# One inverse root per unit, a ring of four for the rotated rows, and a new order of all engines, in an eight-core attention and FFN kernel

## The chip, the cores and the metric

The kernel runs on the eight cores of one Trainium2 chip. Each core does the same program on its own two of sixteen sequences; no core talks to another. The metric is the device time of the slowest core, in microseconds (us). The profile below is that of the slowest core.

## What is computed

The input is 16 sequences of 256 tokens with 128 features. The reference is a causal self-attention with one head of 16 dimensions (1 in the sketch), and then six layers of local attention and a gated FFN (2). The six layers take nearly all the time.

```python
x = x + attention(layernorm(x))                       # 1: small, once
y = layernorm(x)
for i in range(6):                                    # 2
    q, k, v = split(shift_tokens(y) @ Wqkv[i])        # 16 heads of 64
    q, k = l2norm(q) * q_scale, l2norm(k) * k_scale
    q, k = rotary(q), rotary(k)                       # with cos, sin and a scale by position
    y = local_attention(q, k, v) @ Wo[i] + y          # windows of 32, each with the one before
    a, gate = split(norm(shift_tokens(y)) @ W1[i] + b1)
    y = (a * gelu(gate)) @ W2[i] + b2 + y
x = x + y
```

## The kernel before, in words

**Units and passes.** The work of the six layers is cut into units of 128 tokens. A core has two sequences of two tiles each, so four units (`NT`) per layer and 24 (`UNITS`) in all. Unit `u` of a layer needs the rows that unit `u - 4` left. Each unit does its attention in two passes of eight heads (`CPU = 2`); pass `n = 2u` is the first and `n = 2u + 1` the second. `s` is 0 for q and 1 for k.

**A pass, by engine.** TensorE projects q, k and v, each in three matmuls of 512 columns (`project_high` has two, `project_low` the third). ScalarE squares q and k out of PSUM (`square`). VectorE sums the squares by head (`norms`), and multiplies the projections by the cosine table (`rotate_cos`, into `rotated`) and by the sine table with the halves of a head swapped (`rotate_sin`, into `turned`). The next projection into the same bank has to wait until both products are done. VectorE works out the inverse root of the sums in nine dependent steps (`root`, by a bit trick and two refinements in `inverse_root`). POOL adds the two products in place (`add`) and multiplies them by the root (`norm`). TensorE turns the rows (`transposes`), ScalarE copies them out of PSUM (`queries`, `keys`), and TensorE makes the scores with the mask added by a matmul (`scores`). The softmax is `softmax_top` and `softmax_centre` on VectorE, `exponents` on ScalarE, `softmax_total` on VectorE and `scale` on POOL. `probs_transposed`, `probs_out`, `attend` and `outputs` follow on TensorE and ScalarE in turn. The two passes end in `out_projection`.

**The FFN of a unit.** `add_attention` makes the residual on VectorE. `centred_rows` (TensorE), `ffn_squares` (ScalarE) and `variance` (VectorE) lead to one more column for the inverse root: the second pass's root carries the variance of two units before as a 17th column. `scaled_rows` (ScalarE), `rows_back` (TensorE) and `normalise` (VectorE) make the normalised rows; `hidden` has three chunks, each followed by `gelu` on ScalarE and `gate` on VectorE; `ffn_out` and `add_ffn` end the unit. `split_later_rows` splits the new rows into a high and a low part for the projections of the unit four later.

**Roots today.** Each pass has its own root of 16 columns, or 17 with a variance, so a unit runs two chains of nine steps on VectorE. `root_step` counts them by pass, and POOL's `norm` waits for the chain of its own pass:

```python
                wait(pool, root_step[n % CPU], ROOT * (n // CPU + 1))
```

**Rings.** `rotated`, `turned` and `squares` have two slots by pass, so the cosine product of pass `n` waits for the transposes of pass `n - 2`.

**Order.** Each engine has a list of its own, written out by hand: a loop over `i`, in which `for u in at(i, lag)` runs a step for unit `i - lag` when there is such a unit. Lags count on one engine's list alone; between engines only semaphores order the work. An engine works its list strictly in turn. SP issues the loads of the next layer's weights and, for each pass, the copies that spread `vring`.

Of the kernel before, what the change touches and what calls it, by code (L numbers as in the profile page):

```python
# [19 lines left out]
ALU = mybir.AluOpType  # L20
# [30 lines left out]
ROOT = 9  # L51

# [69 lines left out]
def build(nc, a, out):  # L122
    with ExitStack() as ctx:
# [31 lines left out]
        root_y = sb("root_y", [128, 2, 2 * HPC + 1])  # L155
        root_t = sb("root_t", [128, 2, 2 * HPC + 1])
# [35 lines left out]
        for r, room in enumerate(rooms):  # L192
# [13 lines left out]
            q_done k_done v_done sq_q sq_k rot_q rot_k add_q add_k ssq_q ssq_k var_in norm_q norm_k qt_done kt_done  # L206
# [8 lines left out]
        root_step = [sem(f"root_step{h}") for h in range(CPU)]  # L215
# [7 lines left out]
        def chunk_cols(c):  # L223

            first = (c % 3) * INNER + (c // 3) * COLS
            return slice(first, first + COLS)

# [67 lines left out]
        def _(pe):  # L295
# [77 lines left out]
            def transposes(n, s):  # L373

                wait(pe, W.norm_k if s else W.norm_q, n + 1)
                if s == 0:
                    wait(pe, W.pt_out, 2 * turns["p"])
                    turns["q"] += 1
# [5 lines left out]
                for hp in range(PAIRS):  # L384
                    ins = transpose(bank[:, 128 * hp:128 * hp + 128],  # L385
                                    rotated[:, n % 2, s, 128 * hp:128 * hp + 128], ident[:])
# [23 lines left out]
            def probs_transposed(n):  # L410
                wait(pe, W.scaled, n + 1)
                wait(pe, W.qbd_out, 2 * turns["q"])
# [96 lines left out]
            for i in range(UNITS + 12):  # L509
                for u in at(i, 7):  # L510
                    probs_transposed(CPU * u)
                for u in at(i, 6):
                    project_low(CPU * u + 1, 1)
                    transposes(CPU * u, 1)
                for u in at(i, 8):
                    centred_rows(u)
                for u in at(i, 6):
                    project_high(CPU * u, 2)
                    project_low(CPU * u, 2)
                    transposes(CPU * u, 0)  # L520
                for u in at(i, 7):
                    attend(CPU * u)
                for u in at(i, 6):
                    project_high(CPU * u + 1, 2)
                    project_low(CPU * u + 1, 2)
                for u in at(i, 5):
                    project_high(CPU * u, 0)
                    project_high(CPU * u, 1)
                for u in at(i, 7):
                    probs_transposed(CPU * u + 1)  # L530
                for u in at(i, 6):
                    scores(CPU * u)
                for u in at(i, 5):
                    project_low(CPU * u, 0)
# [664 lines left out]
```

## Time and profile before

| | |
|---|---|
| median of three runs | 493.66 us (493.45 to 494.09) |
| the profiled execution | 494.23 us |
| its span, slowest core | 492.3 us |
| spans of the eight cores | 488.2 to 492.3 us |
| TensorE granted clock, mean of the slowest core | 0.989 |
| TensorE busy | 439.9 us, 89% |
| VectorE busy | 434.7 us, 88% |
| ScalarE busy | 401.9 us, 82% |
| POOL busy | 327.7 us, 67% |

PE is TensorE, PEld its weight load, DVE VectorE, ACT ScalarE, POOL GpSimd. A row of the timeline has the start of an instruction, or of several alike, from the span's start, how long it took, the engine, the line, what it writes and reads, and how many there were. Instructions of one engine overlap by their latency, so the time that one costs is the distance between two starts. A bracket at the end has the idle time before the row and what ended it.

### The profile page before, as it was taken

Reading aid. Unit: us, or ns where it says so; the run is one execution under the profiler, and the core shown is the slowest. Engines: PE = TensorE matmul, PEld = TensorE weight load, DVE = VectorE, ACT = ScalarE, POOL = GpSimd, SP = SyncE. Lnnn points to the kernel's source line nnn. Section 1 sums busy time; section 2 is a strip of 40 time slices with the busy share of each in tenths; the row PEclk is TensorE's granted clock in tenths of the full one; section 3 lists DMA queues with packets and bytes.
Section 4 is the critical chain, followed back from the end, with each engine's and each line's share of the span. In section 5 each row is a group of like instructions: output and inputs, shape, how many; then the busy total and the mean of one; then the engine's idle time right before and its main releaser. Section 6 shows DMA issues by size and latency. Waiting matters only on the chain.

```text
span 492.3 us, 14388 instructions; the slowest of 8 cores (488.2 to 492.3 us)
## 1 busy us (share of the span) xinstructions
PE 439.9 (89%) x5025; PEld 361.6 (73%) x5072; DVE 434.7 (88%) x1240; ACT 401.9 (82%) x790; POOL 327.7 (67%) x298
## 2 busy tenths in 40 slices
PE   0857798999999999999999999999999999999975
PEld 0445476887887787878788878788788778878873
DVE  4478999999999999999999999999999999999744
ACT  2543787988989989999989999889899988889851
POOL 3537777768768778688686786885877866666400
PEclk9999899999999999999999999999999999999988
DMA  7504011063001071101161101251100410110100
GB/s 207 159 1 151 21 46 34 3 186 114 22 24 35 23 234 48 37 10 33 45 214 45 45 2 32 79 197 30 44 18 18 130 32 5 44 33 3 51 7 11
DMA packets 19746, 30.46 MB, mean 62 GB/s; under 512 B 2142, under 2 KB 12380, under 8 KB 18908
## 3 DMA queue, kind: packets, MB, share of 16 engines
q1 hardware_dynamic: 19532, 27.97, 18.6%
q10 hardware_dynamic: 144, 1.57, 1.0%
q8 instruction: 42, 0.69, 0.6%
q14 instruction: 28, 0.23, 0.2%
HBM read 18.26 MB, written 0.26 MB: 38 GB/s over the span
## 4 chain that ended last, share of the span: by engine, by line
PE 33%; DVE 29%; POOL 17%; issue 13%; ACT 6%; DMA 1%; DVEq 1%; ACTq 0%; POOLq 0%
POOL rotated L1121 10%; POOL rotated L1109 6%; PE bank L404 6%; PE bank L434 6%; PE bank L363 4%; DVE turned L692 4%; DVE ssq L697 4%; PE bank L385 3%; PE bank L364 3%; PE bank L370 3%; DVE rotated L680 3%; DVE total L750 3%; ACT squares L941 2%; PE bank L416 2%; DVE hid L777 2%
## 5 line engine op out<-in xcount | busy, mean ns | idle before, releaser
L1121 POOL TENSOR_TENSOR rotated<-rotated,root_y 128x512 f32<-128x512 f32 x96 | 99.3, 1045 | 105.1 <-DVE root_y L594 101.6
L1109 POOL TENSOR_TENSOR rotated<-rotated,turned 128x512 f32<-128x512 f32 x96 | 123.0, 1281 | 0.5
L941 ACT ACTIVATE squares<-bank 128x512 f32<-128x512 f32 x96 | 56.7, 594 | 25.7 <-PE bank L370 25.6
L363 PE MATMUL bank<-w_lo,xs_hi 128*128 128x512 f32 x144 | 67.1, 466 | 5.9 <-DVE rotated L680 4.3
L680 DVE TENSOR_TENSOR rotated<-bank,tab 128x512 f32<-128x512 f32 x96 | 65.6, 683 | 1.3 <-ACT squares L941 0.6
L385 PE MATMUL bank<-ident,rotated 128*128 128x128 f32 x384 | 59.8, 282 | 7.1 <-POOL rotated L1121 7.0
L872 ACT ACTIVATE pt<-bank 64x512 f32<-64x512 f32 x96 | 56.8, 592 | 11.2 <-PE bank L416 8.8
L692 DVE TENSOR_TENSOR turned<-bank,tab 128x512 f32<-128x512 f32 x96 | 63.3, 680 | 0.5 <-ACT squares L941 0.5
L697 DVE TENSOR_REDUCE ssq<-squares 128x8 f32<-128x512 f32 x96 | 62.9, 677 | 0.0
L404 PE MATMUL bank<-k_t,qbd 128*64 128x64 f32 (+1 forms) x1536 | 55.3, 225 | 8.5 <-issue 2.9
L434 PEld LDWEIGHTS bank<-pt,vring 128*64 128x64 f32 x1536 | 51.0, 137 | 14.2 <-issue 11.8
L385 PEld LDWEIGHTS bank<-ident,rotated 128*128 128x128 f32 x384 | 43.3, 142 | 22.9 <-POOL rotated L1121 19.9
L872 ACT ACTIVATE qbd<-bank 64x512 f32<-64x512 f32 x96 | 56.6, 590 | 4.0 <-PE bank L385 0.8
L1113 POOL TENSOR_TENSOR probs<-probs,total 128x512 f32<-128x512 f32 x48 | 50.1, 1044 | 14.0 <-DVE total L753 14.0
L434 PE MATMUL bank<-pt,vring 128*64 128x64 f32 x1536 | 57.6, 226 | 2.0 <-ACT pt L872 2.0
L404 PEld LDWEIGHTS bank<-k_t,qbd 128*64 128x64 f32 x1536 | 48.7, 138 | 14.1 <-issue 14.1
L370 PE MATMUL bank<-w_hi,xs_lo 128*128 128x512 f32 x144 | 58.8, 435 | 0.0
L364 PE MATMUL bank<-w_hi,xs_hi 128*128 128x512 f32 x144 | 58.7, 408 | 0.0
L480 PE MATMUL bank<-f_n,w 128*128 128x128 f32 (+1 forms) x288 | 50.1, 302 | 4.5 <-DVE f_n L770 1.0
L1083 POOL TENSOR_TENSOR w_lo<-raw,w_hi 128x512 fp32r<-128x512 f32 x36 | 45.1, 1273 | 13.3 <-DVE vring L610 8.1
L446 PE MATMUL bank<-ot,wo 128*128 128x128 f32 x384 | 51.5, 278 | 0.0
L446 PEld LDWEIGHTS bank<-ot,wo 128*128 128x128 f32 x384 | 49.2, 194 | 1.9
(113 smaller groups left out, 851.7 us busy)
## 6 DMA issues: line engine op xcount, KB each, us to landing
vring<-vring SPq DMA_DIRECT2D x48, 192.0 KB, 2.4
raw<-in_wqkv SPq DMA_DIRECT2D x5, 1536.0 KB, 7.9
wo<-in_wo SPq DMA_DIRECT2D x6, 512.0 KB, 5.6
w<-in_w SPq DMA_DIRECT2D x6, 341.0 KB
raw<-in_wqkv ACTq DMA_DIRECT2D x1, 1536.0 KB, 12.0
vring<-vring SPq DMA_DIRECT2D x24, 64.0 KB, 2.3
qks<-in_qks SPq DMA_DIRECT2D x6, 128.0 KB, 2.9
w<-in_w SPq DMA_DIRECT2D x6, 128.0 KB
```

The costliest lines, as they stand in the source:

```text
L363: mm(dst[:], xh, w_lo[:, buf, cols], start=True, stop=False)
L370: mm((p_q, p_k, p_v)[which][:], xs_lo[:, u % NT, :], w_hi[:, u // NT % 2, chunk_cols(hh * 3 + which)], start=False, stop=True).then_inc((W ...
L385: ins = transpose(bank[:, 128 * hp:128 * hp + 128], rotated[:, n % 2, s, 128 * hp:128 * hp + 128], ident[:])
L404: ins = mm(p_s[64 * p:64 * p + 64, at + skip:at + 2 * WIN], qbd[:, n % 2, hp, w, :, :].rearrange("p e t -> p (e t)"), k_t[:, slot, hp, WIN ...
L434: ins = mm(o[:, :, j, :], vring[:, n % RING_V, j, 128 * hp + DH * k:128 * hp + DH * k + DH], pt[:, n % 2, 2 * quad + j, p, :, WIN * k:WIN ...
L446: ins = mm(p_f[:, 0:TILE], wo[:, layer % 2, PAIRS * hh + k, :], ot[:, (CPU * u + hh) % RING_V, k, :], start=(hh == 0 and k == 0), stop=(hh ...
L680: v.tensor_tensor(rotated[:, n % 2, s, :].rearrange("p (h d) -> p h d", h=HPC), src, cos, ALU.mult).then_inc((W.rot_q, W.rot_k)[s], 1)
L692: v.tensor_tensor(turned[:, n % 2, s, :].rearrange("p (h x f) -> p h x f", h=HPC, x=2), swapped, sin, ALU.mult).then_inc((W.rot_q, W.rot_k ...
L697: v.tensor_reduce(ssq[:, n % 2, HPC * s:HPC * s + HPC], squares[:, n % 2, s, :].rearrange("p (h d) -> p h d", h=HPC), AX.X, ALU.add).then_ ...
L872: return A(dst, src, ACT.Copy)
L1109: gp.tensor_tensor(x, x, turned[:, n % 2, s, :], ALU.add).then_inc((W.add_q, W.add_k)[s], 1)
L1121: gp.tensor_tensor(x, x, root_y[:, n % 2, HPC * s:HPC * s + HPC].unsqueeze(2).to_broadcast([128, HPC, DH]), ALU.mult).then_inc((W.norm_q, ...
```

## The change

Three things are changed.

1. One inverse root per unit. The sums of both passes lie side by side in 32 columns (`SUMS`), with the variance of two units before (`LATER`) as the 33rd, in two slots by unit. One chain of nine steps takes the place of two, on one semaphore `root_step`. `norm` of either pass waits for it, and so the first pass's norm now waits for the sums of the second.
2. `rotated` has four slots (`RING_V`) and not two. The cosine product of pass `n` waits for the transposes of pass `n - 4`.
3. The lists of all four engines are placed anew, with other lags. Two waits on the shared bank `p_a` become two-sided: `transposes` of q and `probs_transposed` each wait for `queries` and for `probs_out`.

```diff
+SUMS = 2 * HPC * CPU
+LATER = 2
-        rotated = sb("rotated", [128, 2, 2, COLS])
+        rotated = sb("rotated", [128, RING_V, 2, COLS])
-        ssq = sb("ssq", [128, 2, 2 * HPC + 1])
+        ssq = sb("ssq", [128, 2, SUMS + 1])
...
-                wait(dve, W.qt_done if s == 0 else W.kt_done, n - 1)
+                wait(dve, W.qt_done if s == 0 else W.kt_done, n - RING_V + 1)
...
+            def root(u, first, last):
+                w = u - LATER
+                cols = slice(0 if u < UNITS else SUMS, SUMS + (1 if w >= 0 else 0))
+                s, y, t = ssq[:, u % 2, cols], root_y[:, u % 2, cols], root_t[:, u % 2, cols]
                 for k in range(first, last):
+                    wait(dve, W.root_step, ROOT * u + k)
+                    if k == 0 and u < UNITS:
+                        wait(dve, W.ssq_q, CPU * u + CPU)
+                        wait(dve, W.ssq_k, CPU * u + CPU)
...
-                wait(pool, root_step[n % CPU], ROOT * (n // CPU + 1))
+                wait(pool, W.root_step, ROOT * (n // CPU + 1))
```

The new lists, each step with its lag in brackets, u.0 and u.1 for the two passes:

```
TensorE: project q u.1 (5), finish (9), transposes q u.0 (6), out_projection 0 (7), hidden 1 (8),
  attend u.1 (7), transposes q u.1 (6), scores u.0 (6), hidden 0 (8), transposes k u.1 (6), hidden 2 (8),
  out_projection 1 (7), ffn_out (8), scores u.1 (6), centred_rows (7), project_high k, q u.0 (4),
  probs_transposed u.0 (6), project v u.0 (4), project_low q, k u.0 (4), attend u.0 (6), rows_back (7),
  transposes k u.0 (5), project v u.1 (4), probs_transposed u.1 (6), project k u.1 (4)
VectorE: norms q, rotate_cos q u.1 (4), top, centre u.0 (5), gate 0, 2 (7), finish (8), add_attention (6),
  add_ffn (7), total u.0 (5), top, centre u.1 (5), variance (6), root step 0 (4), split_later_rows (3),
  root steps 1 to 8 (4), total u.1 (5), rotate_sin k u.0 (3), normalise (6), rotate_cos q, rotate_cos k,
  rotate_sin q, norms q, norms k u.0 (3), rotate_cos k, norms k, rotate_sin q, rotate_sin k u.1 (3), gate 1 (6)
ScalarE: scaled_rows (8), square q u.0, values u.0 (5), outputs u.0 (7), keys u.0 (6), probs_out u.1 (7),
  square k, square q u.1 (5), queries u.0 (6), gelu 1 (8), values u.1 (5), outputs u.1 (7), queries u.1 (6),
  gelu 0 (8), keys u.1 (6), gelu 2 (8), exponents u.0 (6), split_later_rows (4), split_next_weights (5),
  ffn_squares (7), exponents u.1, probs_out u.0 (6), square k u.0 (4)
POOL: add q u.0 (1), norm k u.1 (2), add k u.0, add k u.1 (1), split_next_weights, scale u.0 (2),
  norm k u.0 (1), scale u.1 (2), later_tables (-2), norm q u.0, add q u.1, norm q u.1 (1)
```

## Rows read from the trace of the kernel before

**Rows 1.** The page, busy time of each engine over the span.

```profile
PE 439.9 (89%) x5025; PEld 361.6 (73%) x5072; DVE 434.7 (88%) x1240; ACT 401.9 (82%) x790; POOL 327.7 (67%) x298
```

**Rows 2.** Timeline of VectorE, within one period of the steady part.

```profile
255.16 0.73 DVE L786 SCALAR_TENSOR_TENSOR X<-bank,vecs,Y 64x128 f32<-64x128 f32 x2
...
260.57 0.28 DVE L714 TENSOR_SCALAR ssq<-ssq 128x16 f32<-128x16 f32 x1
...
262.73 0.69 DVE L737 TENSOR_REDUCE top<-bank 128x8 f32<-128x512 f32 x1
...
264.06 0.68 DVE L697 TENSOR_REDUCE ssq<-squares 128x8 f32<-128x512 f32 x1
...
265.26 0.40 DVE L770 TENSOR_SCALAR f_n<-bank,vecs 128x128 f32<-128x128 f32 x1
265.57 0.68 DVE L750 TENSOR_REDUCE total<-probs 128x8 f32<-128x512 f32 x1
...
266.41 1.28 DVE L692 TENSOR_TENSOR turned<-bank,tab 128x512 f32<-128x512 f32 x2
```

**Rows 3.** Timeline of VectorE, first rotation work of units 0, 4 and 23.

```profile
35.43 0.69 DVE L697 TENSOR_REDUCE ssq<-squares 128x8 f32<-128x512 f32 x1
...
102.86 0.67 DVE L697 TENSOR_REDUCE ssq<-squares 128x8 f32<-128x512 f32 x1
...
442.98 0.68 DVE L697 TENSOR_REDUCE ssq<-squares 128x8 f32<-128x512 f32 x1
```

**Rows 4.** Timeline of TensorE, within one period of the steady part.

```profile
271.93 1.09 PE L491 MATMUL bank<-hid,w 128*128 128x128 f32 x6
...
278.68 0.60 PE L416 MATMUL bank<-ident,probs 128*128 128x128 f32 x4
279.43 1.15 PE L404 MATMUL bank<-k_t,qbd 128*64 128x64 f32 x32
...
281.16 1.20 PE L434 MATMUL bank<-pt,vring 128*64 128x64 f32 x32
282.29 0.66 PE L385 MATMUL bank<-ident,rotated 128*128 128x128 f32 x4
282.78 0.27 PE L461 MATMUL bank<-ident,f_x 128*128 128x128 f32 x1
...
285.36 1.15 PE L404 MATMUL bank<-k_t,qbd 128*64 128x64 f32 x32
286.44 1.32 PE L480 MATMUL bank<-f_n,w 128*128 128x128 f32 x8
287.52 0.48 PE L363 MATMUL bank<-w_lo,xs_hi 128*128 128x512 f32 x1
...
288.30 1.05 PE L446 MATMUL bank<-ot,wo 128*128 128x128 f32 x8
289.11 0.47 PE L363 MATMUL bank<-w_lo,xs_hi 128*128 128x512 f32 x1
```

**Rows 5.** Timeline of POOL, an add in the steady part and the last norms.

```profile
259.52 1.30 POOL L1109 TENSOR_TENSOR rotated<-rotated,turned 128x512 f32<-128x512 f32 x1
...
459.43 2.05 POOL L1121 TENSOR_TENSOR rotated<-rotated,root_y 128x512 f32<-128x512 f32 x2 [1.81 <-DVE root_y L594]
```

**Rows 6.** Timeline of ScalarE, within one period of the steady part.

```profile
276.15 1.20 ACT L872 ACTIVATE qbd<-bank 64x512 f32<-64x512 f32 x2
277.38 0.60 ACT L872 ACTIVATE k_t<-bank 128x512 f32<-128x512 f32 x1
277.87 0.59 ACT L872 ACTIVATE ot<-bank 128x512 f32<-128x512 f32 x1
...
284.83 1.28 ACT L1004 ACT_TABLE_LOAD   x1
286.13 0.37 ACT L1004 ACTIVATE hid<-bank,vecs 128x128 f32<-128x128 f32 x1
286.39 0.59 ACT L872 ACTIVATE ot<-bank 128x512 f32<-128x512 f32 x1
```

More of the change, by code:

```diff
@@ L226, in chunk_cols, with sums_of @@
             return slice(first, first + COLS)
+        def sums_of(array, n, s):
+            u, hh = divmod(n, CPU)
+            first = HPC * (2 * hh + s)
+            return array[:, u % 2, first:first + HPC]
         def shifted(src, b, t):
@@ L377, in transposes @@
                     wait(pe, W.pt_out, 2 * turns["p"])
+                    wait(pe, W.qbd_out, 2 * turns["q"])
                     turns["q"] += 1
@@ L411, in probs_transposed @@
                 wait(pe, W.scaled, n + 1)
+                wait(pe, W.pt_out, 2 * turns["p"])
                 wait(pe, W.qbd_out, 2 * turns["q"])
@@ L544, in _ @@
                     transposes(CPU * u + 1, 0)
+                    scores(CPU * u)
                 for u in at(i, 8):
-                    rows_back(u)
+                    hidden(u, 0)
                 for u in at(i, 6):
@@ L804, in _ @@
             for i in range(UNITS + 11):
+                for u in at(i, 4):
+                    norms(CPU * u + 1, 0)
+                    rotate_cos(CPU * u + 1, 0)
                 for u in at(i, 5):
-                    root(CPU * u, 5, 6)
-                    root(CPU * u, 6, 7)
-                    root(CPU * u, 7, ROOT)
+                    softmax_top(CPU * u)
+                    softmax_centre(CPU * u)
+                for u in at(i, 7):
+                    gate(u, 0)
+                    gate(u, 2)
@@ L827, in _ @@
+                for u in at(i, 5):
+                    softmax_total(CPU * u + 1)
+                for u in at(i, 3):
+                    rotate_sin(CPU * u, 1)
+                for u in at(i, 6):
+                    normalise(u)
+                for u in at(i, 3):
+                    rotate_cos(CPU * u, 0)
+                    rotate_cos(CPU * u, 1)
+                    rotate_sin(CPU * u, 0)
+                    norms(CPU * u, 0)
+                    norms(CPU * u, 1)
                     rotate_cos(CPU * u + 1, 1)
@@ new lines, in _ @@
+            for i in range(UNITS + 11):
+                for u in at(i, 8):
+                    scaled_rows(u)
+                for u in at(i, 5):
+                    square(CPU * u, 0)
+                    values(CPU * u)
+                for u in at(i, 7):
+                    outputs(CPU * u)
+                for u in at(i, 6):
+                    keys(CPU * u)
+                for u in at(i, 7):
+                    probs_out(CPU * u + 1)
+                for u in at(i, 5):
+                    square(CPU * u + 1, 1)
+                    square(CPU * u + 1, 0)
+                for u in at(i, 6):
+                    queries(CPU * u)
+                for u in at(i, 8):
+                    gelu(u, 1)
+                for u in at(i, 5):
+                    values(CPU * u + 1)
+                for u in at(i, 7):
+                    outputs(CPU * u + 1)
+                for u in at(i, 6):
+                    queries(CPU * u + 1)
+                for u in at(i, 8):
+                    gelu(u, 0)
+                for u in at(i, 6):
+                    keys(CPU * u + 1)
+                for u in at(i, 8):
+                    gelu(u, 2)
+                for u in at(i, 6):
+                    exponents(CPU * u)
+                for u in at(i, 4):
+                    split_later_rows(u)
+                for u in at(i, 5):
+                    split_next_weights(u)
+                for u in at(i, 7):
+                    ffn_squares(u)
+                for u in at(i, 6):
@@ L1058, in _ @@
                     exponents(CPU * u + 1)
                     probs_out(CPU * u)
-                for u in at(i, 11):
-                    ffn_squares(u)
+                for u in at(i, 4):
+                    square(CPU * u, 1)
         @block.gpsimd
```

271 lines of the change are left out of this document (98 added, 173 removed).

## The prediction

> **What bounds the kernel now.** I read the page first, for each engine's busy share, then one period of each engine's timeline in the middle of the run, and last the places where the pipeline fills and drains.
>
> The page [rows 1] names no single bound: TensorE and VectorE are both busy for nearly nine tenths of the span. The timeline of VectorE decides it [rows 2]: from the reduce at 262.73 to the sine product at 266.41 one instruction follows the other at 0.60 us for each 512-column operation, and nothing waits. The period follows from the two ends of the steady part [rows 3]: unit 4's first rotation work starts at 102.86, unit 23's at 442.98, so (442.98 - 102.86) / 19 = 17.90 us per unit. VectorE's instruction count sets that period. TensorE [rows 4] has little more room: six projections at 0.78 are 4.68, two scores with their mask 2 x (0.35 + 1.08), two attends at 1.13, six groups of four transposes at 0.45, two output projections at 0.81, three hidden chunks at 0.54, the FFN's output 0.95 and two small ones 0.25: 16.9 us. So taking work off VectorE can give at most 1 us per unit before TensorE is the bound.
>
> Outside the steady part lie 102.86 us before it and 492.3 - 442.98 = 49.3 us behind unit 23's start. The profiled execution took 494.23, 1.9 above its span and 0.6 above the median of 493.66.
>
> **One root instead of two.** A root with its split inside takes 262.73 - 260.57 = 2.16 us [rows 2]. Of this 0.12 is its first step, held until POOL's add ends (260.57 + 0.28 against 259.52 + 1.30, [rows 2, 5]), and about 0.1 is the next reduce waiting for the scores. The other root is gone, some 1.6 to 1.8 us. The one that is left has 16 more columns in eight steps; 512 columns take 0.68, so a column costs at most 1.3 ns and the eight steps 0.17. I take 2.1 for variance, root and split. VectorE's own sum falls to 17.9 - 1.7 + 0.2 = about 16.4. That is no longer the bound, so this sum alone says nothing of the new period; what the engines wait for does.
>
> That held first step also has a rule. The Trainium skill ("SBUF — State Buffer", section "Who interferes with whom") says that a VectorE operation in a two-port mode, or with two SBUF inputs, and a GpSimd operation exclude each other for a whole instruction. The trace agrees, with 0.12 us here.
>
> **Ring of four for the rotated rows.** `rotate_cos` of a pass waits for the transposes of four passes back, where it waited for those of two passes back. The instructions are the same; it costs nothing and only permits the new order.
>
> **The order.** I follow each engine's new list with durations from the rows, and look for the loop of waits that closes on itself one unit later. Time 0 is the start of the projection of k for the second pass (`project_high(CPU * u + 1, 1)`), which must wait for both rotations of k of the first pass.
>
> *TensorE to the next scores:* two projections 1.56; transposes 0.49 (282.29 to 282.78); output projection 0.81; hidden 1 0.54; attend 1.13; transposes and mask 0.75 (278.68 to 279.43); scores 1.08 (285.36 to 286.44). Sum 6.36.
> *TensorE on to the residual:* hidden 0 0.54, transposes 0.49, hidden 2 0.54, output projection 0.81, FFN output to its last result 0.95 (1.09 in [rows 4], less a wait for its gate that should go). Sum 3.33.
> *VectorE from there:* `add_ffn` 0.77; total and reciprocal 0.84 (265.57 to 266.41); top and centre of the second pass 1.33 (262.73 to 264.06); variance, root and split 2.1; the other total 0.84; three rotation products 1.8; `normalise` 0.31; end of the last and its signal 0.13. Sum 8.12. It ends with `rotate_cos` of k, which releases the projection at time 0 of the next unit.
> The loop is 6.36 + 3.33 + 8.12 = **17.81 us**.
>
> A second loop runs over ScalarE [rows 6]: k and q of the second pass are projected at 1.76; square 0.49; queries 1.23; table load 1.30; gelu 0.26; values and outputs 0.98; queries 1.23; gelu 0.26; keys 0.49; gelu 0.37; table load 1.30; exponents 0.60 and signal 0.05. VectorE's first total can start at 10.32. The loop above reaches it at 6.36 + 3.33 + 0.77 = 10.46. So ScalarE runs 0.14 behind being the bound, and on units with a halo copy about level.
>
> POOL is no bound: it waits for the root today (1.81 at 459.43, [rows 5]) and has the same twelve operations and fewer than 15 us of work. The wait of `gate(u, 1)` for its gelu, about 1.1 us on VectorE, is hidden: VectorE is 1.5 us ahead there, because its list needs 16.4 of 17.8. The tables of a layer, moved on POOL, and SP's copies find their engines idle.
>
> So the period goes from 17.90 to 17.8, not to 16.4: most of what is taken off VectorE turns into a wait for TensorE. Bounds: 17.6, if the transposes take their shortest and the FFN's output 0.7 instead of 0.95; 18.1, if each of TensorE's changes of operation costs 0.05 more. I take 17.8.
>
> **Fill.** Today unit 0 starts to rotate at 35.43 and unit 4 at 102.86 [rows 3]: 16.9 per unit, for VectorE is full in the fill too (two roots per unit, one of them held by POOL). In the new order unit 0 starts about 1.6 later (its v is projected ahead of its last q and k), at 37.0. The loop above is shorter while its FFN and softmax terms are empty. I get 11.5 to unit 1, 14.6 to unit 2, 14.8 to unit 3 (the loop without hidden 1 and `add_ffn`, with the softmax of the unit before) and 17.6 to unit 4, whose rows need unit 0's end. Unit 4 starts at 95.5; with 1 us for waits that this count leaves out, 96.5. Bounds 93.5 and 100: fill gain 3 to 9, taken as 6.4.
>
> **Drain.** Today unit 23's norms start 459.43 - 442.98 = 16.45 after its first rotation, and the end comes 32.9 later. In the new order the root is done 2.2 + 6.36 + 3.33 + 0.77 + 0.84 + 1.33 + 1.9 = 16.7 after the first rotation, but the second pass's norm then stands behind two norms and a scale at 1.05 and an add at 1.3 [rows 5]: 4.4 later. The drain grows from 49.3 to 16.7 + 32.9 + 4.4 = 54.0; bounds 51 and 57.
>
> **Sum.** 96.5 + 19 x 17.8 + 54.0 = 488.7; plus 1.9 outside the span, less 0.6 to the median: **490.0 us**, 0.7% faster.
>
> **Rivals.**
> *Slower: ScalarE's chain becomes the bound.* Its list from `square` to the exponents has no idle time in it, and three of its results (hidden 0, the transposes of k, hidden 2) arrive within 0.1 us of their use. If each comes 0.1 late, the total starts at 10.7 and the period is 18.05 to 18.1; with the weight splits on it in three of four units perhaps 18.2. Each 0.1 us is 1.9 us in all. It decides against the change from 18.04 on (fill and drain together gain 1.7, the 0.2% is 1 us, and 19 x 0.14 is 2.7). At 18.2: 497.6. For it: three results without slack. Against it: the sum above has 0.14 in hand.
> *Much faster: no loop of waits holds, and TensorE sets the period.* At 17.2 the time is 478.6. For it: TensorE's own sum is 16.9. Against it: the loop above has nothing in it that can overlap.
> *No change: the fill does not shorten*, because unit 0's longer chain (its first norm waits for both passes) delays unit 4 as much as the missing root gives. Unit 4 then starts at 100, and the time is 493.5.
> *The shared port.* If POOL's scale of the first pass ran into the root, the root's first step would be held for up to the scale's 1.05 us: period 18.7, time 507. The scale is released 1.4 us ahead of the root and takes 1.05, so about 0.3 lies between them.
> The rule behind that last rival is the one named above from "SBUF — State Buffer".
>
> **How the numbers follow.** Forecast (period 17.6 to 18.0, fill gain 4 to 8) 0.55; ScalarE's chain 0.20; TensorE as bound 0.10; no change 0.12; shared port 0.03. A measurement tells 0.2%, 1 us, from no change. Faster is the forecast, the TensorE case and a little of the rest: 0.66; slower 0.23, same 0.11. The range runs from 484 (period 17.6, fill gain 8) to 497 (period 18.15), which leaves out the port case, most of the TensorE case and the worst of ScalarE's.
>
> **What would show it.** In the changed profile: one root of nine steps per unit on VectorE, each 0.01 to 0.03 longer; VectorE busy about 92% of a period, with its idle time ahead of `gate(u, 1)`, of `add_ffn` and of the first total; TensorE waiting briefly for the rotation of k ahead of the second pass's projection; unit 4's first rotation near 96.5; periods of 17.8; the last norms some 33 + 4 us ahead of the end. If VectorE shows no waits at `add_ffn` and the period lies under 17.4, the loop was wrong. If the first total waits for the exponents by more than 0.2 us in every unit, the ScalarE rival is right. If unit 4 starts after 100, the fill was wrong.

## The result and the profile after

The changed kernel takes 501.12 us (median of 4 runs, 501.01 to 501.39) against 493.76 of the kernel before on the same chip: 1.0154 times as long, interval 1.0141 to 1.0166. The forecast was 490.0, range 484 to 497. Its profiled execution has a span of 499.6 us, against 492.3.

The page of the changed kernel, each engine's busy time:

```profile
PE 448.4 (90%) x5072; PEld 362.7 (73%) x5072; DVE 404.6 (81%) x1024; ACT 398.0 (80%) x790; POOL 326.1 (65%) x298
```

Against [rows 1] VectorE has lost 30.1 us of work and 216 instructions and falls from 88% to 81% of a longer span. ScalarE and POOL do what they did; TensorE is busy 8.5 us more; the drain will explain a part of it.

The 7.3 us are found by cutting the span as [rows 3] do. First rotation work of units 0, 4 and 23 on VectorE (a sine product in the new order, where it was a reduce), and the last step of unit 23's root:

```profile
36.50 0.69 DVE L701 TENSOR_TENSOR turned<-bank,tab 128x512 f32<-128x512 f32 x1 [1.78 <-ACT squares L935]
```

```profile
97.72 0.68 DVE L701 TENSOR_TENSOR turned<-bank,tab 128x512 f32<-128x512 f32 x1
```

```profile
438.24 0.68 DVE L701 TENSOR_TENSOR turned<-bank,tab 128x512 f32<-128x512 f32 x1
...
455.21 0.20 DVE L603 SCALAR_TENSOR_TENSOR root_y<-root_t,root_y 128x33 f32<-128x33 f32 x1
```

| part | before | forecast | after | after less before |
|---|---|---|---|---|
| to unit 4's first rotation | 102.86 | 96.5 | 97.72 | -5.1 |
| 19 periods, units 4 to 23 | 340.1 (17.90 each) | 338.2 (17.80) | 340.5 (17.92) | +0.4 |
| unit 23's first rotation to the end | 49.3 | 54.0 | 61.4 | +12.1 |
| span | 492.3 | 488.7 | 499.6 | +7.3 |

The fill gained nearly what was forecast, the period is the same as before, and the drain lost it all.

**The steady part.** VectorE in one period of the changed kernel; it answers to [rows 2]:

```profile
271.93 0.69 DVE L757 TENSOR_REDUCE total<-probs 128x8 f32<-128x512 f32 x1 [0.25 <-ACT probs L965]
...
274.22 0.14 DVE L737 TENSOR_SCALAR ssq<-f_var 128x1 f32<-128x1 f32 x1
...
276.25 0.68 DVE L757 TENSOR_REDUCE total<-probs 128x8 f32<-128x512 f32 x1
...
284.63 0.35 DVE L784 SCALAR_TENSOR_TENSOR hid<-bank,vecs,hid 128x128 f32<-128x128 f32 x1 [0.72 <-ACT hid L998]
```

From the variance at 274.22 to the next total at 276.25 are 2.03 us, for the one root that is left (2.1 forecast, 2.16 for one of the two before). VectorE now waits for ScalarE: 0.72 at `gate(u, 1)` and 0.25 at the first total. TensorE in the same stretch, which answers to [rows 4]:

```profile
291.85 0.66 PE L425 MATMUL bank<-ident,probs 128*128 128x128 f32 x4 [0.32 <-POOL probs L1109]
...
293.94 1.20 PE L443 MATMUL bank<-pt,vring 128*64 128x64 f32 x32 [0.26 <-ACT pt L866]
```

It waits 0.32 for POOL's scale of the first pass and 0.26 for ScalarE's copy of it. Work was taken off VectorE, and VectorE now waits in its place: of the 250 us from 150 to 400 it is busy for 222.2, before for 237.0. TensorE is busy for as much as before (240.7 and 240.2).

**The drain.** TensorE of the changed kernel, the first scores (L412) of unit 22, both of unit 23, and two groups that run ahead of the latter: `probs_transposed` (L425) and `attend` (L443):

```profile
445.79 1.15 PE L412 MATMUL bank<-k_t,qbd 128*64 128x32 f32 x32
...
453.17 0.66 PE L425 MATMUL bank<-ident,probs 128*128 128x128 f32 x4 [1.43 <-POOL probs L1109]
455.25 2.03 PE L443 MATMUL bank<-pt,vring 128*64 128x64 f32 x32 [1.43 <-ACT pt L866]
...
466.25 1.15 PE L412 MATMUL bank<-k_t,qbd 128*64 128x64 f32 x32
...
470.62 1.15 PE L412 MATMUL bank<-k_t,qbd 128*64 128x64 f32 x32
```

The same of the kernel before, the first scores of unit 22 and both of unit 23:

```profile
440.44 1.15 PE L404 MATMUL bank<-k_t,qbd 128*64 128x32 f32 x32
...
457.41 1.15 PE L404 MATMUL bank<-k_t,qbd 128*64 128x64 f32 x32
...
463.68 1.15 PE L404 MATMUL bank<-k_t,qbd 128*64 128x64 f32 x32
```

Before, unit 23's scores start 457.41 - 442.98 = 14.4 and 20.7 after its first rotation; after, 466.25 - 438.24 = 28.0 and 32.4. From the first scores to the end are 34.9 before and 33.4 after, so all of the loss is there when the scores begin. It is no disturbance of the last unit: unit 22's scores start 445.79 - 420.41 = 25.4 after that unit's first rotation in the changed kernel, and 440.44 - 425.09 = 15.35 in the kernel before. Every unit is on its way 10 us longer. Between two units that costs nothing, for the period is the same; behind the last one it is paid.

POOL in the drain of the changed kernel, the first pass's norm of q, and the last two norms (two instructions in one row); it answers to [rows 5]:

```profile
457.49 1.05 POOL L1117 TENSOR_TENSOR rotated<-rotated,root_y 128x512 f32<-128x512 f32 x1
...
459.90 2.05 POOL L1117 TENSOR_TENSOR rotated<-rotated,root_y 128x512 f32<-128x512 f32 x2
```

And the two kernels in slices, the changed one first: the stretch, its length, busy time of TensorE, its weight loads, VectorE, ScalarE and POOL with their instructions, TensorE's granted clock, and the DMA share:

```profile
450.00:455.00 5.00, 2.40 (x40) 1.73 (x38) 4.30 (x15) 2.90 (x7) 1.04 (x1) 0.90 0.01 2
455.00:460.00 5.00, 4.69 (x43) 3.98 (x43) 1.58 (x5) 2.33 (x5) 4.37 (x5) 0.50 0.02 5
460.00:465.00 5.00, 4.38 (x38) 4.07 (x39) 0.18 (x1) 3.45 (x6) 1.95 (x2) 0.58 0.00 0
...
475.00:480.00 5.00, 4.42 (x41) 3.67 (x42) 1.73 (x7) 2.56 (x5) 1.04 (x1) 0.50 0.00 0
480.00:485.00 5.00, 5.00 (x48) 4.66 (x46) 0.35 (x1) 2.31 (x4) 0.00 (x0) 0.53 0.02 3
```

```profile
450.00:455.00 5.00, 4.83 (x39) 3.84 (x39) 4.74 (x14) 4.74 (x10) 4.21 (x4) 1.00 0.01 3
455.00:460.00 5.00, 4.79 (x103) 4.10 (x100) 4.63 (x16) 4.04 (x8) 3.19 (x4) 1.00 0.38 108
460.00:465.00 5.00, 4.30 (x62) 3.69 (x60) 2.08 (x6) 4.14 (x7) 2.52 (x3) 1.00 0.06 16
...
475.00:480.00 5.00, 5.00 (x33) 5.00 (x33) 1.35 (x5) 1.58 (x4) 0.00 (x0) 0.68 0.01 3
```

After TensorE had waited twice for 1.43 us (453.17, 455.25) where the next units' projections used to stand, its granted clock fell to 0.50, the 1.2 GHz level: `attend` takes 2.03 instead of 1.20. In the kernel before the same stretches run at 1.00 until 475.

The waits alone do not bring the fall. Core 0 of the same execution has the same two waits (1.41 and 1.43 us) and stays at 1.00 until 485. Two of its slices, its `attend` and first scores, and its last two norms on POOL:

```profile
450.00:455.00 5.00, 2.95 (x45) 2.14 (x43) 4.38 (x15) 2.92 (x6) 1.04 (x1) 1.00 0.00 0
455.00:460.00 5.00, 3.12 (x43) 2.31 (x43) 2.02 (x8) 3.44 (x7) 3.97 (x4) 1.00 0.02 7
```

```profile
455.80 1.20 PE L443 MATMUL bank<-pt,vring 128*64 128x64 f32 x32 [1.43 <-ACT pt L866]
...
463.96 1.15 PE L412 MATMUL bank<-k_t,qbd 128*64 128x64 f32 x32
```

```profile
460.45 2.05 POOL L1117 TENSOR_TENSOR rotated<-rotated,root_y 128x512 f32<-128x512 f32 x2
```

Core 0 starts unit 23 at 438.79 and ends at 495.3: its drain is 56.5, and its scores come 25.2 after the first rotation, as unit 22's do. So with its clock at 1.00 until 485 the program makes a drain of 56.5, and the 61.4 of the slowest core hold 4.9 more that go with the half clock. Of the eight cores four have 56.5, three 59.3 and one 61.4; before, all eight lie between 47.2 and 49.4. Why the clock falls on some cores and not on others is open.

### The profile page after: what moved, and what is told of

Read it like the earlier page. It is cut to its first block, busy times and chain, and to the rows that moved or that the text cites. A ratio compares the mean times of both kernels' runs of the same rounds, so it can differ in the third digit from the quotient of the medians.

```text
span 499.6 us, 14172 instructions; the slowest of 8 cores (493.3 to 499.6 us)
## 1 busy us (share of the span) xinstructions
PE 448.4 (90%) x5072; PEld 362.7 (73%) x5072; DVE 404.6 (81%) x1024; ACT 398.0 (80%) x790; POOL 326.1 (65%) x298
## 4 chain that ended last, share of the span: by engine, by line
ACT 36%; PE 33%; DVE 12%; issue 12%; DMA 3%; POOL 2%; SPq 1%; ACTq 0%; DVEq 0%; POOLq 0%
PE bank L443 9%; ACT qbd L866 7%; ACT pt L866 6%; ACT L965 6%; PE bank L393 4%; PE bank L370 4%; ACT hid L998 4%; DVE top L744 3%; DVE probs L751 3%; DVE total L757 3%; ACT probs L965 3%; PE bank L377 3%; PE bank L455 3%; ACT k_t L866 3%; PE bank L371 3%
## 5 line engine op out<-in xcount | busy, mean ns | idle before, releaser
L1117 POOL TENSOR_TENSOR rotated<-rotated,root_y 128x512 f32<-128x512 f32 x96 | 100.4, 1046 | 60.8 <-DVE root_y L603 57.3
L689 DVE TENSOR_TENSOR rotated<-bank,tab 128x512 f32<-128x512 f32 x96 | 63.6, 683 | 9.2 <-issue 8.3
L443 PEld LDWEIGHTS bank<-pt,vring 128*64 128x64 f32 x1536 | 53.3, 142 | 21.5 <-ACT pt L866 18.4
L443 PE MATMUL bank<-pt,vring 128*64 128x64 f32 x1536 | 60.1, 232 | 8.4 <-ACT pt L866 8.1
L393 PE MATMUL bank<-ident,rotated 128*128 128x128 f32 x384 | 61.5, 283 | 2.2 <-ACT qbd L866 1.4
L935 ACT ACTIVATE squares<-bank 128x512 f32<-128x512 f32 x96 | 54.7, 597 | 9.5 <-PE bank L377 8.3
L412 PEld LDWEIGHTS bank<-k_t,qbd 128*64 128x64 f32 x1536 | 48.7, 138 | 15.1 <-issue 15.1
L866 ACT ACTIVATE qbd<-bank 64x512 f32<-64x512 f32 x96 | 56.5, 589 | 2.6 <-PE bank L393 1.4
L412 PE MATMUL bank<-k_t,qbd 128*64 128x64 f32 (+1 forms) x1536 | 55.3, 225 | 0.0
L784 DVE SCALAR_TENSOR_TENSOR hid<-bank,vecs,hid 128x128 f32<-128x128 f32 (+1 forms) x72 | 25.0, 347 | 35.5 <-ACT hid L998 34.9
L377 PE MATMUL bank<-w_hi,xs_lo 128*128 128x512 f32 x144 | 50.8, 408 | 0.0
L965 ACT ACTIVATE probs<-probs 128x512 f32<-128x512 f32 x48 | 30.3, 631 | 24.7 <-DVE probs L751 24.3
```

Of the source, the lines that this page charges most:

```text
L377: mm((p_q, p_k, p_v)[which][:], xs_lo[:, u % NT, :], w_hi[:, u // NT % 2, chunk_cols(hh * 3 + which)], start=False, stop=True).then_inc((W ...
L393: ins = transpose(bank[:, 128 * hp:128 * hp + 128], rotated[:, n % RING_V, s, 128 * hp:128 * hp + 128], ident[:])
L412: ins = mm(p_s[64 * p:64 * p + 64, at + skip:at + 2 * WIN], qbd[:, n % 2, hp, w, :, :].rearrange("p e t -> p (e t)"), k_t[:, slot, hp, WIN ...
L443: ins = mm(o[:, :, j, :], vring[:, n % RING_V, j, 128 * hp + DH * k:128 * hp + DH * k + DH], pt[:, n % 2, 2 * quad + j, p, :, WIN * k:WIN ...
L689: v.tensor_tensor(rotated[:, n % RING_V, s, :].rearrange("p (h d) -> p h d", h=HPC), src, cos, ALU.mult).then_inc((W.rot_q, W.rot_k)[s], 1)
L866: return A(dst, src, ACT.Copy)
```

## The experiments

Theory A: the common root lets go of unit 23's first pass only when the second is reduced, so its scores come late, and the drain shows it. Rivals: POOL's chain of norms sets the drain; TensorE's half clock does; the lists of the last passes do, wherever the root stands; or the loss lies in the period, with ScalarE as its bound. Each ratio below is to the kernel before, run on the same chip as the variant; its medians there are 493.4 to 494.0.

### The half clock

Filler projections into an idle bank in the drain of the changed kernel; then the same in the kernel before.

```diff
+            def filler(u, count):
+                if u >= UNITS:
+                    wait(pe, W.rot_k, 2 * CLOCKS)
+                    for _ in range(count):
+                        mm(p_k[:], xs_hi[:, 0, :], w_hi[:, (DEPTH - 1) % 2, 0:COLS], start=True, stop=True)
...
+                for u in at(i, 4, 2):
+                    filler(u, 4)
```

> The changed kernel, with 15 filler projections per unit on TensorE into the idle bank p_k, in the places where the projections of two more units would stand; their result is not used. Theory (the loss is in the drain, and about half of it is TensorE at half clock there): the granted clock stays at 1.0 from 455 to 485 us, the drain shrinks from 61.4 us by 4 to 6, and the time falls from 501.1 to 495 to 497. Rival (the drain is set by the order, the chain over POOL's add, norms and scale, and the clock only costs where TensorE waits anyway): within 1 us of 501.1.

498.06 us, 1.010 of before (1.0083 to 1.0117): 3.1 less than the changed kernel (2.7 by the two ratios), where 495 to 497 were expected. The drain of its slowest core did shrink by 4.1, from 61.4 to 57.3, and on all eight cores it is 56.2 to 57.3. Slices of this run:

```profile
450.00:455.00 5.00, 4.50 (x56) 3.60 (x55) 4.28 (x13) 2.90 (x7) 1.04 (x1) 1.00 0.00 0
455.00:460.00 5.00, 4.74 (x54) 3.81 (x53) 2.83 (x12) 3.33 (x7) 3.03 (x4) 1.00 0.02 7
...
480.00:485.00 5.00, 4.31 (x56) 3.70 (x52) 2.56 (x9) 1.95 (x6) 0.00 (x0) 1.00 0.04 13
```

With TensorE kept busy (4.50 of 5 us in 450 to 455, where it had 2.40) the clock stayed at 1.00 to 485. So the half clock costs about 3 us of the time, net of what the fillers cost themselves; it is a part, not the whole.

> The kernel before with 15 filler projections per unit in the places of the projections of the two units past the last (into the bank of k, read by nobody). The granted clock of its drain was 0.68 in 475 to 480 and 0.66 in 485 to 490 only, against 0.50 to 0.58 from 455 on in the changed kernel. If the half clock costs before as little as these slices say, 492 to 493.5; if the fillers stand in the way of its tighter drain, 494 to 496.

498.11, 1.0103 (1.0074 to 1.0132), more than either case expected, though its clock was 1.00 to 485 too. There the fillers stand in TensorE's list ahead of work that is ready (the first pass's scores start at 458.27 and not at 457.41, with no wait in front of them), and cost 4.1 against the kernel before on that chip. In these two kernels a filler pays only where the engine would wait anyway.

### POOL's norms

The last unit's add of q of the second pass goes ahead of its first norm.

```diff
                 for u in at(i, 1):
+                    if u == UNITS - 1:
+                        add(CPU * u + 1, 0)
                     norm(CPU * u, 1)
...
-                    add(CPU * u + 1, 0)
+                    if u < UNITS - 1:
+                        add(CPU * u + 1, 0)
```

> The changed kernel, with the last unit's add of q for the second pass moved ahead of its first norm on POOL, where POOL waits for the root. It takes one add, 1.3 us, out of the chain that the prediction counted in the drain. If that chain sets the drain: 1.3 us less, 499.8. If TensorE's half clock sets it (the norm of q is done at 460.9, its transposes start at 465.4): within 0.5 us of 501.1.

501.87, 1.0175 (1.0158 to 1.0191): no gain. But the chain is not shorter by the whole add of 1.3. The add now runs beside the root on VectorE, and the root's first step ends with it:

```profile
454.12 0.97 DVE L721 TENSOR_SCALAR ssq<-ssq 128x32 f32<-128x32 f32 x1
```

That step takes 0.17 in the changed kernel, so the root is 0.8 late and the run tests a chain some 0.6 shorter. The trace of the changed kernel says the same of the last norms more plainly: q's is done at about 460.9, and its transposes start at 465.44 without a wait. The last norms are not what the scores wait for.

### The loop in the period

`normalise` moves behind the second sine product, so that rotation of k is done earlier and TensorE's projection of k of the second pass doesn't wait.

```diff
-                for u in at(i, 6):
-                    normalise(u)
...
                     rotate_sin(CPU * u, 0)
+                for u in at(i, 6):
+                    normalise(u)
...
```

> The changed kernel, with normalise moved on VectorE's list from behind the sine product of k to behind that of q; the same instructions. Theory (the period of 17.92 us is the loop TensorE to add_ffn to rotate_cos of k and back, in which normalise stands with 0.31 us): the period falls to about 17.6, and the time by 19 to 23 times 0.3, to 494 to 495.5. Rival (the period is the sum of ScalarE's or TensorE's own work): within 1 us of 501.1.

501.18, 1.0158 (1.0138 to 1.0178): a miss. TensorE in the changed kernel, `probs_transposed`, the projection and the transposes of q that follow, and then the projection and the transposes in this run:

```profile
296.70 0.60 PE L425 MATMUL bank<-ident,probs 128*128 128x128 f32 x4
297.16 0.50 PE L370 MATMUL bank<-w_lo,xs_hi 128*128 128x512 f32 x1
...
298.66 0.61 PE L393 MATMUL bank<-ident,rotated 128*128 128x128 f32 x4
```

```profile
297.21 0.48 PE L370 MATMUL bank<-w_lo,xs_hi 128*128 128x512 f32 x1
...
298.80 0.63 PE L393 MATMUL bank<-ident,rotated 128*128 128x128 f32 x4
```

In the changed kernel the projection follows `probs_transposed` after 0.46, in this run after 0.36 (296.85 to 297.21): the wait is gone. The transposes of q then wait instead, 0.34 behind the last projection and not 0.22, for the bank that ScalarE's `probs_out` empties. So a second loop, over total, scale, `probs_transposed`, `probs_out` and scores, reads as long as the first within about 0.1 us. That it holds the period is argued from these rows; no run shortens it alone.

Eight root steps on 32 columns into an unused array, behind the root, in every unit:

```diff
                     root(u, 7, ROOT)
+                for u in at(i, 4):
+                    root_again(u)
```

> The changed kernel, with eight root steps more per unit on VectorE, right behind the root, on 32 columns and into an array that nothing reads. They are 1.8 us per unit. Theory (the root stands in the loop of waits, and VectorE's idle time lies elsewhere): the period goes from 17.9 to 19.7, the time to 540 to 546. Rival (VectorE idles 1.5 us per unit, so only what exceeds it costs): period 18.2, time 505 to 510.

568.05, 1.1518 (1.1497 to 1.1538): (568.05 - 501.12) / 24 = 2.79 per unit. That the whole root lies in the loop is shown, and the rival of an idle VectorE is not; the size is 0.9 more than expected. VectorE, then POOL, of this run:

```profile
316.30 1.05 DVE L596 TENSOR_TENSOR more_t<-more_y 128x32 f32<-128x32 f32 x1
317.38 0.19 DVE L598 SCALAR_TENSOR_TENSOR more_t<-more_t,ssq 128x32 f32<-128x32 f32 x1
```

```profile
316.25 1.05 POOL L1127 TENSOR_TENSOR rotated<-rotated,root_y 128x512 f32<-128x512 f32 x1 [2.44 <-DVE root_y L605]
```

The second step takes 1.05 where the others take 0.19: it stands still while POOL's norm runs, and ends with it. This is the rule of the Trainium skill ("SBUF — State Buffer", section "Who interferes with whom") which the prediction weighed with 0.12 us, and in a rival with 1.05; here the trace shows the whole instruction.

Gelu replaced by identity, in both kernels, so that no table is loaded:

```diff
-                A(hid[0:w, c, :], p_hid[c][0:w, TILE:2 * TILE], ACT.Gelu,
+                A(hid[0:w, c, :], p_hid[c][0:w, TILE:2 * TILE], ACT.Identity,
```

> The changed kernel with gelu replaced by the identity (so the FFN's gate is left linear), which spares ScalarE both table loads of a unit, 2.6 us. Theory (the loop over TensorE and VectorE is within 0.1 us of that over ScalarE): the period falls by 0.1 to 0.3, the time to 490 to 496 with some 3 us in the drain. Rival (ScalarE's own work is the bound): the period falls by 1 us or more, the time to 470 to 476.

498.10, 1.0089 (1.0074 to 1.0104).

> The kernel before with gelu replaced by the identity, as above. VectorE bounds it, so the period stays 17.9 and only the drain shortens: 489 to 492.

493.35, 0.9997 (0.9987 to 1.0006). Both lie above what was expected. Without 2.6 us of table loads per unit the changed kernel gains 3.0 in all and the other nothing: ScalarE's amount of work bounds neither.

### Where the loss lies: fewer layers

Both kernels with the last three of six layers left out (12 units instead of 24).

```diff
-UNITS = DEPTH * NT
+UNITS = LAYERS * NT
...
```

> The changed kernel with three of the six layers (12 units; the last three layers are left out). Theory (steady parts equal, the loss sits in the drain, which every length of run has once): slower than the other kernel with three layers by the same 7 us; twelve units less take 12 x 17.92 = 215 us off 501.1, so 286. Rival (the loss is spread over the units, 0.3 us each): slower by half of it, 3.7 us.

> The kernel before with three of the six layers (the last three are left out). Theory: 12 x 17.90 = 214.8 us off 493.7, so 279. Rival (the loss is spread over the units): 282, if 286 holds for the changed kernel.

286.04 and 279.42, as expected. The difference is 6.6 us with 12 units and 7.4 with 24; a unit costs (501.12 - 286.04) / 12 = 17.92 after and (493.76 - 279.42) / 12 = 17.86 before. Nearly all of the loss is paid once, not per unit.

### The common root in the drain

First with new lists for the last pass of the loop, which pull unit 23's attention ahead of unit 21's FFN; the root stays common. Then the same lists, and a root of its own for the first pass of unit 23 alone.

```diff
+                transposes(a, 0)
+                attend(b - CPU)
+                out_projection(z - 1, 0)
+                scores(a)
...
+                attend(b)
+                hidden(z - 2, 2)
+                ffn_out(z - 2)
```

> The changed kernel with the lists of the last pass of the loop written anew, the root left common: unit 23's attention stands ahead of unit 21's FFN on TensorE, VectorE and ScalarE, so scores of the first pass follow their transposes and one output projection, the exponents come ahead of the gelus, and attend of the last pass ahead of hidden. Theory A (the drain is long because the common root releases unit 23's first pass late; the lists behind it cost the rest): the scores of unit 23's first pass can start some 2.5 us earlier than at 466.25, not more, because the root still ends 17 us after the first rotation; the time falls by the waits in the lists alone, to 495 to 498. Theory B (the lists alone make the drain long, the root's place costs nothing): the whole 9 us that the half clock does not explain come back, 491 to 493.

```diff
+            def early_root(u):
+                wait(dve, W.ssq_q, CPU * u + 1)
+                wait(dve, W.ssq_k, CPU * u + 1)
...
+                if early:
+                    wait(pool, W.early_step, ROOT)
```

> As the run before, and for unit 23 alone the first pass has a root of its own again, of 16 columns, some 8 us ahead of the common one, with its norms, transposes, scores and exponents moved up behind it. Everything else is the same, and one root of eight steps is added (about 1.7 us on VectorE, once). Theory A: the scores of unit 23's first pass start near 455 instead of 466, the second pass follows the common root by some 8 us, and the time falls by 3 to 4 more, to 491 to 494. Theory B: no further gain, the same time as the run before or the 1.7 of the added root more.

509.27 (1.0317; 1.0301 to 1.0332) and 502.50 (1.0181; 1.0163 to 1.0199). The lists are a loss of 8 us, which neither theory had. Against that base the early root, with the first pass's steps moved up behind it, gives 6.8, not the 0 of theory B. The first scores of unit 23 in the first of the two runs, and both in the second:

```profile
464.24 1.15 PE L412 MATMUL bank<-k_t,qbd 128*64 128x64 f32 x32
```

```profile
457.98 1.15 PE L413 MATMUL bank<-k_t,qbd 128*64 128x64 f32 x32
...
466.24 1.15 PE L413 MATMUL bank<-k_t,qbd 128*64 128x64 f32 x32
```

The scores came earlier than in the changed kernel in both runs, by up to 8.3 us (457.98 against 466.25), but the end did not. VectorE of the second run, residual of unit 22, normalised rows of unit 22, residual of unit 23:

```profile
468.77 0.60 DVE L810 TENSOR_TENSOR Y<-bank,X 64x128 f32<-64x128 f32 x2
...
479.93 0.41 DVE L819 TENSOR_SCALAR f_n<-bank,vecs 128x128 f32<-128x128 f32 x1
...
486.92 0.61 DVE L810 TENSOR_TENSOR Y<-bank,X 64x128 f32<-64x128 f32 x2 [0.64 <-PE bank L456]
```

As these rows read, unit 21's FFN, put behind attention, holds up the rows of unit 22, and those hold up the output projection of unit 23. The early root has a price of its own too: its first two steps run beside POOL's adds and take 1.20 each instead of 0.17.

> The kernel with the early root for unit 23 and the new lists, with filler projections as in the first run of the study where projections stood, and between the steps of the last pass. Theory A with the half clock as the second cause: 2 to 3 less than without the fillers, 489 to 492, and faster than the kernel before. Rival: with attention pulled ahead TensorE is no longer what the last unit waits for, and the fillers change nothing or cost up to 1.

507.02 (1.0266; 1.0249 to 1.0284), 4.5 more than without fillers: a miss, and a loss as in the kernel before.

Next the early root with unit 21's FFN in its old place; then also unit 23's last attend, projections and residual ahead of unit 22's FFN; then this tail alone, in the changed kernel and in the kernel before.

```diff
+                out_projection(z - 1, 0)
+                hidden(z - 2, 1)
+                attend(b - CPU)
...
+                probs_transposed(a)
+                scores(b)
```

> The changed kernel with a root of its own for unit 23's first pass and that pass's norms, transposes, scores, top, centre, exponents and total moved up behind it; the rest of the lists, unit 21's FFN too, as in the changed kernel. The added root delays the common one from 455.4 to about 458. Theory A (the second pass's scores came 15 us behind the common root because the whole first pass stood between, where before only 4.4 lay there): the scores of the second pass come at 467 to 468 instead of 470.6 and the attends 3 us earlier, time 497 to 499.5. Rival (TensorE's list with FFN and attention of units 21 and 22 sets the drain, whenever the norms come): the scores of the second pass stay at 470 to 472, time 500.5 to 502.

```diff
+                attend(b)
+                out_projection(z, 0)
+                out_projection(z, 1)
+                centred_rows(z)
+                for c in (1, 0, 2):
+                    hidden(z - 1, c)
```

> The run before, and unit 23's last attend, both of its output projections, its residual, variance and root ahead of unit 22's FFN. Theory A with a loss in the tail: 3 to 4 less than the run before, 493 to 496. Rival (FFN of unit 22 only moves behind and stands in the way of unit 23's own, as unit 21's did in the earlier list): no gain, or a loss up to 3.

> The changed kernel with the tail of the run before alone; the root stays common. Attend of the last pass at about 480 instead of 482.3 and the residual 3 us earlier. If the tail holds a loss of its own: 498 to 499. Rival as in the run before: 501 to 504.

> The kernel before with the same kind of tail for its last unit: outputs ahead of gelu 0, the second output projection and centred rows ahead of hidden 1 and 2 or right behind them, the residual ahead of two gates. By its timeline variance moves from 481.3 to about 479.9 and the end with it: 492.3, 0.3% faster than before. Rival (the half clock and FFN of unit 22 take it back): within 0.1% of before.

499.92 (1.0130; 1.0116 to 1.0145), 500.71 (1.0145; 1.0131 to 1.0160), 501.58 (1.0155; 1.0139 to 1.0171) and 493.42 (0.9996; 0.9987 to 1.0005). The early root gives only 1.2 here: the second pass's scores still stand behind unit 22's attention and unit 21's FFN in TensorE's list. The tail is worth nothing in either kernel.

Last, each of two parts of the change alone in the kernel before: the first pass of unit 23 held until the root of its second, and the ring of four. In the first, the held pass's transposes, copies and scores are also moved back on the lists of TensorE and ScalarE, and its norms behind the adds on POOL, as a list that is worked in turn would otherwise stand still at them.

```diff
-                wait(pool, root_step[n % CPU], ROOT * (n // CPU + 1))
+                last = n == CPU * (UNITS - 1)
+                wait(pool, root_step[1 if last else n % CPU], ROOT * (n // CPU + 1))
...
```

> The kernel before, with the norms of unit 23's first pass held until the root of its second pass, as with a common root, and its transposes and scores put behind that on TensorE and ScalarE, its norms behind the adds on POOL; nothing else of the change. Theory (a last unit whose first pass waits for both passes shows the whole delay at the end): its scores move from 457.4 to 463 or 464 and those of the second pass from 463.7 to 467 or 468; time 497 to 499. Rival (the root's place costs nothing in a drain, the new order of the lists alone lost the 12 us): 493.5 to 495.

500.00, 1.0122 (1.0107 to 1.0137): 6.2 more than before, above the 3 to 5 expected, and far from the rival's 0 to 1.5. POOL's four norms, the scores, and two slices of this run:

```profile
459.35 4.04 POOL L1133 TENSOR_TENSOR rotated<-rotated,root_y 128x512 f32<-128x512 f32 x4 [1.80 <-DVE root_y L601]
```

```profile
464.40 1.98 PE L404 MATMUL bank<-k_t,qbd 128*64 128x64 f32 x32
...
470.82 1.15 PE L404 MATMUL bank<-k_t,qbd 128*64 128x64 f32 x32
```

```profile
460.00:465.00 5.00, 3.26 (x21) 2.14 (x23) 0.00 (x0) 1.78 (x3) 3.39 (x4) 0.50 0.01 2
465.00:470.00 5.00, 5.00 (x45) 4.69 (x44) 2.69 (x6) 1.99 (x4) 0.40 (x1) 0.56 0.05 13
```

All four norms run behind the root, as one row of 4.04. The scores come 7.0 and 7.1 later than in the kernel before, and the end 5.8. While the list waits for the norms TensorE's clock falls to 0.50 here too, but that is little of the 6.2: on core 1 the first scores run at the full clock (1.15), and its drain is 54.4 where it was 48.5 before. All eight cores have 54.4 to 55.6. This is the kernel before, with two roots and, but for the steps of that one pass, its own lists; holding one pass of one unit costs it nearly as much as the whole change does.

```diff
-        rotated = sb("rotated", [128, 2, 2, COLS])
+        rotated = sb("rotated", [128, RING_V, 2, COLS])
...
```

> The kernel before with the ring of four for the rotated rows and nothing else of the change. It only lets a rotation start earlier that never waits there: within 0.1% of before, 493.2 to 494.2. Rival (rows at other addresses, or rotations that start earlier and hold up something else): more than 0.2% off.

493.65, 0.9997 (0.9987 to 1.0007). The ring costs nothing and by itself gives nothing.

No version with the whole work was faster than the kernel before by more than the noise.

## Why the prediction was wrong

**The failed step is the drain**: "The drain grows from 49.3 to 16.7 + 32.9 + 4.4 = 54.0." It was 61.4. Two of its terms came out in time. The root was to end 16.7 after the first rotation and ended 17.2 after (455.21 + 0.20 - 438.24). POOL's last norms were to start 4.4 later, at 21.1, and started at 459.90 - 438.24 = 21.7. The term that failed is the 32.9 from those norms to the end, carried over from the kernel before: it was 499.6 - 459.90 = 39.7, 6.8 more.

It was carried over as if the last norms were still what TensorE waits for, and as if TensorE's clock stayed. Before, the first pass's scores were under way (457.41) when the last norms started (459.43), the transposes waited for these norms, and 4.3 later came the second pass's scores. With the common root both passes have their transposes, copies and scores still ahead: 466.25 - 459.90 = 6.4 to the first scores and 10.7 to the second, and TensorE reaches the second pass's transposes of q 465.44 - 460.9 = 4.5 after their norm is done. So the 4.4 for POOL's chain was right in size, but that chain no longer leads to the end.

The half clock of TensorE was not in the sum at all. On core 0, at the full clock, the last norms start 460.45 - 438.79 = 21.7 after the first rotation as well, and the end comes 495.3 - 460.45 = 34.9 later: of the 6.8, 4.9 lie between that core and the slowest. Core 0 of the kernel before, whose clock stays at 1.00 until 480, has 489.4 - 458.19 = 31.2, so without the half clock the term still grows by 3.6 there. Holding the first pass in the kernel before lengthens the drain from 49.3 to 55.6: its last norms start 2.4 later, as four stand in a row, and 3.8 more lie behind them. So the delay that the forecast had in its 4.4 and the growth that it left out of its 32.9 both appear there, with little else changed.

The range ended at 497 because its upper end was a period of 18.15 with the drain at 54; the drain's own bound, 57, stood in neither end.

**The period** had the right size: 17.92 measured, 17.80 forecast, one root at 2.03 for 2.1. Its loop was right only in part. Taking `normalise` out of it gained nothing, and no wait stands at `add_ffn`, where one was forecast. The first total follows ScalarE's exponents instead (waits of up to 0.3 in 7 of 14 units), which is the way of ScalarE's rival, though without its slower period. The forecast had put the two ways only 0.14 apart; that the size held although the other one carries the first total is partly luck. TensorE as the only bound, 17.2, did not come.

**The fill** gained 5.1 of the 6.4 forecast: unit 0 rotates at 36.50 (37.0), unit 4 at 97.72 (96.5).

**The shared port** did not strike in the changed kernel: the root's steps take 0.20. It struck in the run with the longer root, in the one that moved POOL's add (0.97), and in the early roots (1.20 twice).

**VectorE** was busy for 89% of the stretch from 150 to 400 where 92% of a period was forecast, and waited 0.72 at `gate(u, 1)` where 1.1 was forecast.

Of the 10.9 us between the forecast span and the measured one, 7.4 are the drain, 2.3 the period, 1.2 the fill. **Open** is what exactly holds the first pass in the changed kernel, the late root or the lists that were placed to fit it. A held first pass alone costs the kernel before about 6, and the half clock adds close to 5 on the slowest core; the remaining 1 or so of the drain's 12.1 is not assigned. Taking the hold away again gave 6.8 on one set of lists and 1.2 on another. Six variants of the lists did not bring the loss back, and none was tried that keeps the changed order in the period and the whole of the old order behind it.

## What to carry to other kernels

A software pipeline has a period and a depth, and a change can leave the first as it is and lengthen the second. Measure for a unit in the middle how long it takes from its first work to the step that the change holds back; in this kernel that difference was paid once, at the end, with 12 units as with 24. When a drain is forecast from the late event, don't carry over the time behind it: list what had been done by that event before, what is still to do now, and whether the next engine still waits for it. And look at all cores: the slowest one sets the time, and here one core of eight had 4.9 us more of drain than four others of the same execution.

## What the runs showed of the hardware

TensorE's granted clock fell to 0.50 (the 1.2 GHz level) in the drain of the slowest core, after two waits of 1.43 us in a stretch where it was busy for 2.4 of 5 us, and was back at 1.00 in 465 to 470. On four other cores of the same execution it stayed at 1.00 until 480 with the same waits (core 1 was busy for 2.14 of 5 us), so the waits alone do not tell where it falls. Kept busy with filler projections it stayed at 1.00 until 485. VectorE steps on 16 to 32 columns that take 0.17 to 0.20 alone took 0.97 to 1.20 while a norm or an add ran on POOL: small operations were held up to the end of the large one.
